# SyncE passes the branch over the general path ahead of its wait for the last stores

### What is the reference?

```python
h = maximum(layernorm(x), 0)
x1 = swish((adj @ h) @ W + b)
x2 = swish((adj @ x1) @ W + b)
out = x + x2
```

### What was edited?

SyncE's wait for the 17 stores is moved from ahead of the load of the flag to behind the general body, and stands a second time at the start of that body. With a flag of zero SyncE issues the last stores, waits for `flag_ready`, loads the flag, jumps, and then waits for the stores. The other engines' programs are not touched.

```diff
                 sp.wait_ge(residual_added, t + 1)
                 sp.dma_start(tiles(out_v, rb), tiles(x_all, rb)).then_inc(out_stored, 16)
-            sp.wait_ge(out_stored, 16 * (RB + 1))
-
             sp.wait_ge(flag_ready, 1)
             general = sp.value_load(flag[0:1, 0:1], min_val=0, max_val=1)
             with sp.If(general == 1):
+                sp.wait_ge(out_stored, 16 * (RB + 1))
                 for i in range(X_LOADS):
...
                         sp.wait_ge(g_chunk_used, RB * CH + G_SLOTS)
                         sp.dma_start(g_h, x_v).then_inc(g_x_reloaded, 16)
+            sp.wait_ge(out_stored, 16 * (RB + 1))
```

### Where does the old version spend its time?

How to read it: one execution, slowest core, us unless ns; L and a number is a source line. 1 busy time by engine, 2 the same in 40 slices (tenths; PEclk the granted TensorE clock), 3 DMA queues, 4 the chain that set the end, 5 groups by cost and what they waited for, 6 DMA issues and landing times.

```text
span 967.6 us, 12426 instructions
## 1 busy us (share of the span) xinstructions
PE 923.3 (95%) x4354; PEld 431.9 (45%) x4354; DVE 736.6 (76%) x1254; ACT 621.9 (64%) x903; POOL 0.2 (0%) x4
## 2 busy tenths in 40 slices
PE   2879999998999999999999999999999999999997
PEld 0334443444444444444444444444444444545554
DVE  7988889999999988978878798877878533343455
ACT  6946641159798885949586878585848246785711
POOL 0000000000000000000000000000000000000000
PEclk9899999999999999999999999999999999999999
DMA  9999999999999998989899989898989495998601
GB/s 380 400 420 421 421 421 420 422 420 415 386 404 400 408 385 326 395 309 376 317 391 329 413 352 396 323 396 335 374 309 345 195 379 209 422 410 339 245 23 57
DMA packets 48449, 340.73 MB, mean 352 GB/s; under 512 B 5376, under 2 KB 5888, under 8 KB 7808
## 3 DMA queue, kind: packets, MB, share of 16 engines
q1 hardware_dynamic: 48384, 339.89, 88.1%
HBM read 335.68 MB, written 4.19 MB: 351 GB/s over the span
## 4 chain that ended last, share of the span: by engine, by line
PE 82%; DMA 9%; DVE 7%; issue 1%; ACT 0%; DVEq 0%; SPq 0%
PE bank_first L1007 34%; PE bank_unit L1044 21%; PE bank_both L1014 19%; DMA adj_ring<-adj_dram 7%; DVE f_ring L698 2%; PE bank_again L1014 2%; PE bank_z L982 2%; DMA x_parts<-adj_dram 2%; PE bank_unit L1034 1%; DVE unpacked L653 1%; DVE f_ring L693 1%; DVE folded L715 1%; PE bank_again L1034 1%; PE bank_first L1034 1%; PE bank_first L982 1%
## 5 line engine op out<-in xcount | busy, mean ns | idle before, releaser
L1007 PE MATMUL bank_first<-f_ring,h_parts 128*128 128x512 fp8e4 x1944 | 502.7, 383 | 35.4 <-DVE h_parts L681 21.6
L693 DVE SCALAR_TENSOR_TENSOR f_ring<-adj_ring,columns 128x2048 fp8e4<-128x2048 f32 x140 | 318.3, 2287 | 36.5 <-PE bank_both L1014 26.9
L1007 PEld LDWEIGHTS bank_first<-f_ring,h_parts 128*128 128x128 f16 x1944 | 190.2, 99 | 270.5 <-issue 25.5
L512 ACT ACTIVATE signs<-adj_ring 128x2048 uint8<-128x2048 uint32 x126 | 239.9, 1904 | 75.4 <-DMA adj_ring<-adj_dram 74.2
L1014 PE MATMUL bank_both<-f_ring,x_parts 128*128 128x512 fp8e4 x856 | 255.5, 380 | 0.0
L1044 PE MATMUL bank_unit<-unpacked,x_parts 128*128 128x512 fp8e4 x992 | 219.7, 379 | 0.0
L520 ACT ACTIVATE signs<-adj_ring 128x1024 uint8<-128x1024 uint32 x172 | 192.1, 1120 | 12.7 <-DMA adj_ring<-adj_dram 10.8
L698 DVE TENSOR_SCALAR f_ring<-adj_ring 128x2048 fp8e4<-128x2048 f32 x122 | 148.2, 1221 | 24.2 <-PE bank_both L1014 12.8
L1044 PEld LDWEIGHTS bank_unit<-unpacked,x_parts 128*128 128x128 f16 x992 | 97.0, 98 | 113.7
L748 DVE TENSOR_SCALAR unpacked<-packed 128x128 uint32<-128x128 uint32 (+1 forms) x340 | 61.9, 253 | 88.9 <-PE bank_unit L1044 88.9
L1014 PEld LDWEIGHTS bank_both<-f_ring,x_parts 128*128 128x128 f16 x856 | 83.9, 98 | 101.7 <-issue 1.2
(11 more groups left out here) (76 smaller groups left out, 355.1 us busy)
## 6 DMA issues: line engine op xcount, KB each, us to landing
adj_ring<-adj_dram SPq DMA_DIRECT2D x262, 1024.0 KB, 8.4
h_parts<-adj_dram SPq DMA_DIRECT2D x44, 1024.0 KB, 7.5
x_parts<-adj_dram SPq DMA_DIRECT2D x6, 1024.0 KB, 24.2
acc<-x_dram SPq DMA_DIRECT2D x4, 1024.0 KB, 10.0
adj_ring<-x_dram SPq DMA_DIRECT2D x1, 4096.0 KB, 12.1
out_dram<-adj_ring SPq DMA_DIRECT2D x15, 256.0 KB, 2.0
out_dram<-adj_ring SPq DMA_DIRECT2D x2, 128.0 KB, 1.8
w_sb<-w_dram SPq DMA_DIRECT2D x1, 64.0 KB, 20.4
```

What stands on the lines that cost most here:

```text
L512: nc.scalar.activation(signs[:, SCALAR_TOOK[i] % 2, :], words, ACT.Sign, accum_out=filled_direct[:, k:k + 1]).then_inc(scalar_took, 1)
L693: nc.vector.scalar_tensor_tensor(out=to, in0=word, scalar=1.0, in1=code.broadcast_to([P, CHUNK]), op0=ALU.is_equal, op1=ALU.mult, saturate ...
L1007: last = nc.tensor.matmul(bank_first[v.row % 2][:, :], part[:, v.c * TPC + t, :], adj_tile, start=i == FIRST_OF[v.row] and t == 0 and part ...
```

### How fast was the old version?

| | |
|---|---|
| time, median of 3 runs | 971.1 us (970.57 to 971.28) |
| profiled execution's own time | 969.36 us |
| its span | 967.6 us |
| PE busy | 923.3 us (95%) |
| DVE busy | 736.6 us (76%) |
| ACT busy | 621.9 us (64%) |
| `flag` written by DVE, L942 | begins at 954.90 us, takes 0.14 us |
| half stores (L421), issue to landing | 128.0 KB each, median 1.8 us |

### Did it help?

The kernel needs nearly the same time, 0.25% less.

The kernel after takes 967.85 us, the median of 12 runs (966.79 to 969.78). The kernel before, in 12 runs of the same comparison, takes 970.68 us (968.51 to 971.82); the first three of the 12 are the readings of the table of before. The ratio is 0.9975, with a 95% interval of 0.9965 to 0.9984. The profiled execution took 966.79 us over a span of 965.0 us; PE was busy for 922.4 us, DVE for 736.5 us and ACT for 621.4 us, each within 1 us of the values of before.

The account below looks back on a forecast made before the run. The prediction took TensorE to bound nearly all the span, but SyncE's order alone to count at the end. From 971.1 us it took 1.0 us for load and jump, giving 970.1 us, 8 times in 10 between 969.4 and 970.9 us.

Parts of the forecast that it names:

- the sum: Whole kernel: 971.1 us before, less 1.0 us of flag load and jump at SyncE's end, gives 970.1 us.
- the mechanism: At SyncE's end, flag load and jump run under the 1.3 us wait for the stores, saving 0.8 to 1.3 us.
- A gain of over 0.2% would need the time to shift by something else.: Kernel end: gain at most the 1.65 us from the stores' landing to the end, 0.17%; over 0.2% faster had chance 0.10.
- The small transfer as code fetched for the jump: Behind the last stores: 16 GB/s for half a microsecond, some 8 KB, was read as code fetched for SyncE's jump.
- VectorE as the next limit: Kernel end: VectorE's like load and jump start at 964.14 us, half a microsecond ahead of SyncE, and shouldn't become the limit.
- The slower side: Kernel end: jump's code fetch delays the last stores and the wait behind it costs another fetch; about 971.8 us.

Follow-up runs that it names:

- the first comparison: The changed kernel against the kernel before, 12 runs each: medians 967.85 and 970.68 us, ratio 0.9975.
- the two later comparisons: The unedited changed kernel run again, 11 runs each time, against the kernel before: ratios 0.9998 and 0.9981.

### Why was the prediction wrong?

**The main cause of the measured gain.** SyncE's load of the flag, its check and its jump over the general body had stood behind the landing of the last stores. Now they run while the stores land. From VectorE's last addition to the end of the span it was 3.46 us before and 2.27 us after, 1.2 us less; the two further traces of the changed kernel show 2.3 and 2.2 us, that of a copy of the kernel before 3.5 us. One of the changed kernel's traces is level with that of the kernel before up to the last addition (964.16 and 964.14 us) and ends at 966.4 us against 967.6. With only the load ahead of the wait the end was 2.76 us long, so some 0.7 us are the load and some 0.5 us the jump, and with no load and no branch on SyncE at all it was 2.3 us, no shorter than in the changed kernel. With the wait put back and the rest of the change kept, the mean was 1.44 us above that of the changed kernel measured beside it.

**The rest of the measured 2.8 us.** It is no further work of the change that any run shows. In the two profiled executions 1.4 us lie ahead of the last addition, half of it at a fall of the granted clock that came in only one of them, half in a lead that differs by as much between traces of the same kernel. Over all comparisons 34 runs of the changed kernel stand 1.32 us below 80 runs of the kernel before, and not 2.8. Either kernel's executions lie in an earlier and a later group 2 us apart, and overall 30% of them before and 32% after lie in the later one. In the first comparison it was 9 of 12 before and 5 of 12 after, so one median fell in the later group and the other in the earlier. That uneven share is worth (9 - 5)/12 of 1.9 us, the distance of its two groups, or 0.64 us; with the 1.82 us by which the changed kernel is ahead within the groups of that comparison, this makes the 2.46 us between the means (970.55 and 968.09). In the two later comparisons it is ahead by 1.0 to 1.2 us within the groups, as the traces have it, so some 0.6 us of the 1.82 are taken for scatter. Such scatter goes in part with the clock, which made 0.9 us within the changed kernel's earlier group (967.25 us on average in 16 executions with a granted clock of 0.995 or more, 968.14 us in 7 with less); whether it makes these 0.6 us isn't shown, since the clocks of those 12 runs of the kernel before aren't on record. What sets the share of the later group isn't shown either: it was 9 of 12, 3 of 33 and 12 of 35 for the kernel before and 5 of 12, 5 of 11 and 1 of 11 for the changed one, now higher for the one and now for the other. The same two programs compared again gave 0.9998 and 0.9981, and the kernel before compared with itself 0.9996.

**The step that failed: the sum started from 971.1 us.** The sum was 971.1 - 1.0 = 970.1 us, with a range down to 969.4, as if the changed kernel's executions had to lie where the three readings behind 971.1 lay. These were within 0.7 us of each other and all in the later group; over 80 runs the mean of the kernel before is 969.47 us. From that, less the 1.2 us that the trace shows, comes 968.3 us, and 34 runs of the changed kernel gave 968.15. The gain was forecast as 1.0 us, the trace shows 1.2. So the mechanism and its size held, and the level they were taken from was 1.6 us high. In the first comparison itself it was only 0.4 us above the median of before, 970.68 us; there 7 of the 12 executions of the changed kernel lay in the earlier group and 3 of the 12 of the kernel before, and neither the sum nor its range had a term for that. The page of before had the sign of it: its own execution took 969.36 us, outside the three readings of 970.57 to 971.28.

**"A gain of over 0.2% would need the time to shift by something else."** The prediction bounded the gain by the 1.65 us between the landing of the stores and the end. That was right for what the change is shown to do at the end, 1.2 us, and the measured 2.8 us went beyond it by the groups and the scatter just told of, which no run ties to the change. The range had been cut to the size of the gain and left out how much a median of executions can move by itself. The mean of the kernel before alone moved from 970.55 to 969.00 and 969.73 us between comparisons.

**The small transfer as code fetched for the jump: wrong.** The prediction read the some 8 KB that move behind the stores so. The 16 GB/s that moved for half a microsecond behind the stores stayed 1.8 to 2.4 us behind the last addition, although the jump came 1.3 us earlier. A packet of code of 8 KB begins there also in the kernel with no branch on SyncE, 1.7 us behind the last addition. The sum didn't hang on it. The traces show 0.4 to 0.5 us from the branch to SyncE's next instruction, but no packet that begins in that stretch and could be its fetch, neither in the kernel before (966.8 to 967.3 us) nor with the wait put back (968.0 to 968.5 us), where it lies behind all the stores. The Trainium skill's page "Runtime: NRT & Kernel Launch", section "Instruction fetch mechanics", says that a taken branch to a page not yet loaded stalls until a DMA has fetched it. These two traces show the pause and no fetch beside it. So what the jump spends this time on stays open.

**VectorE as the next limit: right that it isn't.** VectorE has a like load and jump behind its last addition. It passes its own branch and reaches the exit at 963.8 us after, 1.1 us behind its last addition, while SyncE gets there at 964.6 us.

**The slower side: didn't come.** It was the fetch for the jump getting in the way of the last stores, and the wait behind the jump costing another, at 971.8 us. In the changed kernel the stores let SyncE go on 1.9 us behind the last addition, as before and as with no branch on SyncE. A late store did show, but in the kernel with the wait put back, where the jump comes after the stores.

### What carries over to other kernels?

Put work that needs no result of a transfer, here the load of a flag and a jump, between the issue of the last store and the wait for it: the wait of 1.3 us had room for the whole 1.2 us that used to follow it, though hardly for more. The Trainium skill's page "DMA: Bandwidth & Descriptors", section "Rules for kernel authors", gives the rule as issuing early and waiting late, so that the fixed setup cost overlaps; the trace agrees, with the wait going from 1.3 to 0.4 us and the end from 3.46 to 2.27 us. When a gain of some 0.1% is sought, read it from the stretch where it acts, and take the level from as many executions as there are: three readings that agree within 0.1% can all lie on one side of a spread of 0.4%. Two traces that are level up to that stretch show the gain best, here 966.4 against 967.6 us.

### What did the runs show of the hardware?

A jump on SyncE costs far more than its record. The branch over the general body is recorded with 45 to 50 ns, but it takes 0.5 us to the next instruction (968.0 to 968.5 us with the wait put back, 965.7 to 966.2 us with the load alone ahead of it). The load of the one-element flag takes 0.46 to 0.48 us, and 0.8 us pass from its start to the branch.

A last store can land some 1.6 us late. In the kernel with the wait put back the half stores were issued by 964.13 us, and the wait was 3.0 us. DMA from 965.0 to 967.0 us of that execution, in 40 slices of 50 ns (busy tenths, GB/s, then the queues):

```profile
DMA  9400006000000000000000110101001000000000
GB/s 492 123 21 0 0 0 164 0 0 0 0 0 0 0 0 0 0 0 0 0 0 0 20 20 0 20 0 20 0 0 20 0 20 20 20 0 0 0 0 0
...
q1 hardware_dynamic: 36, 0.02, 4.8%
q8 instruction: 1, 0.02, 3.4%
q14 instruction: 1, 0.01, 1.7%
```

Almost all of the store is through by 965.15 us. Then nothing of it moves for 0.9 us, and from 966.1 to 966.75 us some eight packets of 1 KB come one behind the other; the DMA share of 966.1 to 966.6 us is 0.07, about one of 16 engines. In the gap lie a packet of code of 8 KB and one of 16 KB, which takes 3.4% of 16 engines over 2 us, or 1.1 us on one engine. In every trace a packet of 16 KB falls near this place; in this one it begins 1.4 us behind the last addition, in those of the kernels before and after 1.65 and 1.54 us behind it, when the stores' packets were through or nearly so. That the code held up the store's last packets on one engine fits, but no run here tests it. This execution, with 970.69 us, is the only profiled one in a later group; the seven others show no late store. So it may be what makes that group, and this stays open.

The clock can fall within one execution of a program and not within the next. Four of the eight traces, of either kind of kernel, show a mean granted clock of 0.57 to 0.73 from 234 to 238 us, and four show 1.00. In all eight PE was busy for 1.52 or 1.53 us of the 4 us up to 234 us; in two of the four the fall had begun by then, with a mean of 0.84 and 0.98 over these 4 us. At its lowest the clock is 0.50, half speed (1.2 of 2.4 GHz), as from 234.5 to 237.5 us in the kernel before. Between the kernel before and the one after this was worth 0.70 us: 0.70 us apart at 221 us, 1.40 us at 250 us.
